# A one-core transformer tower of four sequences: two PSUM banks swapped in a rotation, some PE and DVE steps moved by one place, and the loops over the sequences written out

## The chip, the cores and the metric

The kernel runs on one core of a Trainium2 chip. The metric is the device time of one execution in microseconds (us), and a version's time is the median of its runs. TensorE is called PE here (PEld is its weight load), VectorE DVE, ScalarE ACT, GpSimd POOL and SyncE SP.

## What is computed

Four sequences of 512 tokens go through a token-mixing layer, an attention layer and a feed-forward layer, all in float32. The reference, cut to what matters:

```python
# token layer: e is the one-hot of x, [4, 512, 256]
layer_one = einsum('ts,bsv->btv', pos_embd, e)          # pos_embd: Toeplitz, lower triangular
K, Q = layer_one @ Wk.T, e @ Wq.T
h = where(causal, Q @ K^T, 0) @ (e @ Wv.T) + 0.001
# attention: 16 heads of 16, on the layer norm of h
qkv = layernorm(h) @ qkv_w.T + qkv_b
h = h + softmax(q @ k^T / 4) @ v @ out_w.T + out_b
# feed-forward on the layer norm of h; m1, m2 are products of rows 1 to 16 of it
hid = gelu(x @ W1.T + scale * (x @ m1^T) + b1)          # 1024 wide
h = h + hid @ W2.T + scale * (hid @ m2^T) + b2
```

## The kernel before

The host only lays data out. Each engine has its own program, and semaphores order them by hand. Every fp32 product on PE is made of three passes over high and low parts (`PASSES`), so that most intermediate results are split: ACT copies the high part out of a PSUM bank, DVE subtracts it for the low part.

**Before the first sequence.** SP issues the loads: indices, wq and wk, then the other weights (L231 to L259). PE multiplies wq by wk (L922), ACT and DVE split the result. The token layer of sequence 0 follows: `tok_queries` (L931), `mix_product` (L939, eight matmuls for one half of the vocabulary: four blocks by two parts of the Toeplitz matrix), `ev_product` (L949), and so on up to queries, keys and values. POOL and DVE split the loaded weights meanwhile (L354, L588).

**Maxima.** The softmax needs the maximum of each row. `scores_for_max` (L1023) makes one 128 x 512 block of scores on PE (L1033), 64 of them a sequence, 16 a group of 4 heads; `max_of` on DVE reduces each (L686). `max_bank` says in which bank a block goes: for blocks of number LEAD = 21 and above it is 3 + n % 3. `buffers` says how many of them may be outstanding, so which maximum PE waits for. Blocks 0 to 20 of a sequence are made ahead of its attention, the first 16 of sequence 0 with three banks, between them the token products of sequence 1 (`EV`, `MIX_FIRST`); `keep_busy` are matmuls whose result nobody reads. After the 16 of group g, PE transposes the maxima (`turn_max`, L1040), ACT and DVE split them (`max_high` L451, `max_low` L691), and SP writes them as rows 96 and 97 of the stack of queries (`stack_max`, L287).

**Attention.** 16 steps of four blocks. `scoresT_block` makes one transposed block of scores (L1108), ACT takes its exponential (L503). `weigh_values` (L1119) multiplies a step's four blocks with the values, one step later. Between the blocks stand the score blocks 21 to 63 of the same sequence (`more_scores`), the transposes of the maxima, and from step 10 on the token layer of the next sequence (`between`). Stacks of keys and queries lie in three slots: SP fills the slot of group 3 by `k_rows` and `q_rows` (L270, L279), six DMAs, when scoresT 15 is done. The queries and keys of groups 2 and 3 are `qk_l` 3 and 4, made in banks 2 and 3.

**Feed-forward** (L1274, L1285), beside it blocks 0 to 20 of the next sequence and its products; then the next round.

**Loops.** Each engine has `with eng.Fori(0, B - 1) as b: sequence(b, True)`, a loop of three rounds whose counter is a register, and behind it `sequence(B - 1, False)` in straight code. A wait in the loop compares a semaphore with a value that is computed from the register just before.

The lines of the order around the change:

```python
left = iter(range(LEAD, NG * MG))                       # L1135
if i == 1 and kb == 2 and g + 1 < NG:                   # L1144, in between(s, i)
    turn_max(wait, g + 1)
if (s, i) == (0, 0):                                    # L1181
    wait_next("mix_l", ND)
    wait("qk_l", 4)
if s < LAST:
    more_scores(2 if i == 3 and s in (0, 1, 2, STACK) else 0 if (s, i) == (STACK, 0) else 1)
```

Of the kernel before, what the change touches and what calls it, by code (L numbers as in the profile page):

```python
# [14 lines left out]
P = 128  # L15
B, T = 4, 512
# [3 lines left out]
NT = T // P  # L20
# [29 lines left out]
def tower_kernel(nc, A):  # L50
    ctx = ExitStack()
    with ctx:
# [123 lines left out]
        def max_bank(n, first=False):  # L176


            if n < MG and first:
                return 4 + n % 3  # L180
            if n < FFN_MAX:
                return 5 if n < ONE_BANK else 4 + n % 2
            return 5 if n < LEAD else 3 + n % 3

# [45 lines left out]
        def _(sp):  # L230
            sp.dma_start(idx_row, A["idx"][0].partition_broadcast(P)).then_inc(idx_in, 16)  # L231
            sp.dma_start(idx_col_i[:, :], A["idx_cols"]).then_inc(cols_in, 16)
            sp.dma_start(wstage[:, 3072:3584].rearrange("p (k n) -> p k n", k=ND),
                         A["wq"].rearrange("(k p) n -> p k n", p=P)).then_inc(w_loaded[2], 16)
            sp.dma_start(wstage[:, 3584:4096].rearrange("p (k n) -> p k n", k=ND),
                         A["wk"].rearrange("(k p) n -> p k n", p=P)).then_inc(w_loaded[2], 16)

            sp.dma_start(wstage[:, 0:T], bass.AP(A["v_pad"].tensor, 0, [[1, P], [1, T]])).then_inc(w_loaded[0], 16)
# [80 lines left out]

            with sp.Fori(0, B - 1) as b:  # L320
                sequence(b, True)
# [4 lines left out]
        def _(pool):  # L326
# [74 lines left out]

            with pool.Fori(0, B - 1) as b:
                sequence(b, True)
# [3 lines left out]
        def _(act):  # L407
# [83 lines left out]
            def sequence(b, more):  # L491
# [4 lines left out]
                for s in range(STEPS):  # L496
                    g, kb = s // NT, s % NT
                    for i in range(GH):
                        n = GH * s + i
                        wait("scoresT", n + 1)  # L500
                        if s >= PROBS and i == 0:
                            wait("pv_done", s - PROBS + 1)
                        act.activation(probs_ring[:, s % PROBS, i, :], bank[scoresT_bank(n)], ACT.Exp,  # L503
                                       scale=float(HD) ** -0.5).then_inc(S["exped"], 1)
                        if i == 1 and kb == 2 and g + 1 < NG:
                            max_high(wait, g + 1)
# [53 lines left out]

            with act.Fori(0, B - 1) as b:
                sequence(b, True)
# [3 lines left out]
        def _(dve):  # L566
# [173 lines left out]
            def sequence(b, more):  # L740
# [16 lines left out]
                for n in range(LEAD, NG * MG):  # L757
                    max_of(wait, n)
                    if n % MG == 2 and n > 2 * MG:
                        max_low(wait, n // MG - 1)  # L760
                    if n == 3 * MG - 1:
                        normalise(0)
# [137 lines left out]

            with dve.Fori(0, B - 1) as b:
                sequence(b, True)
# [3 lines left out]
        def _(pe):  # L906
# [20 lines left out]
            def qg_product(wait, j, part):  # L927
# [5 lines left out]
                last.then_inc(S["qg_sum"], 1)  # L933

            def mix_product(wait, j, banks=MIX):
                wait("hot_made", NT)
                for part in range(2):
                    for k in range(NT):
                        last = pe.matmul(bank[banks[j]][:, P * k:T], onehot[:, k, P * j:P * (j + 1)],  # L939
                                         toep[part][:, 0:T - P * k], start=(part == 0 and k == 0),  # L940
                                         stop=(part == 1 and k == NT - 1))
                last.then_inc(S["mix_sum"], 1)

# [79 lines left out]
            def scores_for_max(b, ahead, n, first=False):  # L1023

                g, hd, i = n // MG, n // NT % GH, n % NT
                buffers = 3 if first and n < MG or n >= LEAD else 1 if n < ONE_BANK or n == FFN_MAX else 2
                if n >= buffers:

                    seq_waits(pe, b, ahead)("reduced", n - buffers + 1)
                if n % MG == 0:  # L1030
                    pe.wait_ge(stack_in[g], b * 96 + (ahead * 96 + 96))
                at = T * hd
                pe.matmul(bank[max_bank(n, first)], q_stack[0:80, g % SLOTS, at + P * i:at + P * (i + 1)],  # L1033
                          k_stack[0:80, g % SLOTS, at:at + T], start=True, stop=True).then_inc(S["scores"], 1)
# [36 lines left out]
            for n in range(MG):  # L1071
                scores_for_max(0, 0, n, True)

                if n in (2, 4):
                    second("ev_made", n // 2)
                    ev_product(second, n // 2 + 1, EV_FIRST)
                elif n in (7, 10):
                    j = (n - 7) // 3
                    second("ev_made", ND + j + 1)
                    mix_product(second, j, MIX_FIRST)  # L1080
                else:
                    keep_busy(7, 1)
            turn_max(first, 0)
            scores_for_max(0, 0, MG)
# [10 lines left out]
            def sequence(b, more):  # L1095
# [45 lines left out]
                def between(s, i):  # L1141

                    g, kb = s // NT, s % NT
                    if i == 1 and kb == 2 and g + 1 < NG:  # L1144
                        turn_max(wait, g + 1)
# [25 lines left out]
                for s in range(STEPS):  # L1171
                    g, kb = s // NT, s % NT
                    for i in range(GH):
                        if s == 0 and i < 2:


                            wait_next("ev_made", i + 1)
                        if more and (s, i) == (ATT_STEP + 2, 3):
                            wait_next("att_l", 3)
                        scoresT_block(s, i)  # L1180
                        if (s, i) == (0, 0):  # L1181
                            wait_next("mix_l", ND)
                            wait("qk_l", 4)
                        if s < LAST:
                            more_scores(2 if i == 3 and s in (0, 1, 2, STACK) else 0 if (s, i) == (STACK, 0) else 1)
                        if s >= LAST and i == 2:
# [190 lines left out]

            with pe.Fori(0, B - 1) as b:
                sequence(b, True)
# [44 lines left out]
```

## Time and profile before

| what | us |
|---|---|
| runs | 501.26, 502.16, 509.98 |
| median | 502.16 |
| profiled execution | 501.12 |
| its span, first to last instruction | 499.4 |
| PE, DVE, ACT busy | 470.5, 333.4, 276.2 |

The profile is of one execution, which stands at the lower end of the runs. The time outside the span is 1.7 us. A busy PE is one with an instruction in flight: matmuls are pipelined, so that its busy time also holds waits that are shorter than an instruction. A row of the timeline gives start, duration, engine, line, operation and how many instructions it merges; in brackets, how long the engine was idle before and what ended the idle time. PEclk is the granted clock of PE, 1.00 for 2.4 GHz and 0.5 for 1.2 GHz.

### The profile page before, as it was taken

What the parts mean: (1) busy time and instruction counts of PE and PEld (TensorE: products, weight loads), DVE (VectorE), ACT (ScalarE), POOL (GpSimd) and SP (SyncE); (2) the same over time, 40 slices, a digit from 0 to 9 for tenths busy, and PEclk for the clock granted to TensorE, in tenths of its full rate; (3) what the DMA queues carried; (4) which work ended last, traced back from release to release, by engine and by line L of the source; (5) the groups of instructions that cost most, each with busy time, mean ns of one, the idle gap of its engine ahead of it and who ended that gap; (6) DMA issues with size and microseconds to landing.
All of it is one profiled execution on the core that took longest, in us unless ns stands there. A gap on an engine that the chain in (4) does not pass through costs nothing.

```text
span 499.4 us, 8201 instructions
## 1 busy us (share of the span) xinstructions
PE 470.5 (94%) x2664; PEld 329.5 (66%) x2664; DVE 333.4 (67%) x714; ACT 276.2 (55%) x493; POOL 63.0 (13%) x88
## 2 busy tenths in 40 slices
PE   4989699999999999999999999999999999997994
PEld 2977455575778855575778855575778855435784
DVE  3685878745877888745877888744877887714524
ACT  6664247675354377675354377675354377783440
POOL 4128000000300320000300320000300320001200
PEclk9999969999999999999999999999999999999999
DMA  7527114000350234000350234000350234000001
GB/s 222 190 41 87 43 22 66 3 2 22 71 57 1 42 66 64 1 1 21 71 55 0 41 66 64 1 1 21 71 55 0 41 67 65 3 1 2 0 1 42
DMA packets 14836, 21.12 MB, mean 42 GB/s; under 512 B 3168, under 2 KB 7136, under 8 KB 14816
## 3 DMA queue, kind: packets, MB, share of 16 engines
q1 hardware_dynamic: 14816, 20.87, 23.3%
q8 instruction: 11, 0.18, 0.2%
q14 instruction: 9, 0.07, 0.1%
HBM read 5.92 MB, written 2.10 MB: 16 GB/s over the span
## 4 chain that ended last, share of the span: by engine, by line
PE 77%; DVE 7%; DMA 5%; issue 3%; ACT 3%; SPq 3%; POOL 1%; DVEq 1%; POOLq 0%
PE bank L1108 11%; PE bank L1119 10%; PE bank L1033 10%; PE bank L1274 10%; PE bank L1285 10%; PE bank L913 7%; DMA q_stack<-qk_l 4%; PE bank L1014 4%; DVE row_max L686 3%; PE bank L939 2%; PE bank L949 2%; PE bank L997 2%; PE bank L931 2%; PE bank L1198 2%; SPq L270 1%
## 5 line engine op out<-in xcount | busy, mean ns | idle before, releaser
L686 DVE TENSOR_REDUCE row_max<-bank 128x1 f32<-128x512 f32 x256 | 164.3, 684 | 52.1 <-PE bank L1033 51.0
L503 ACT ACTIVATE probs<-bank 128x512 f32<-128x512 f32 x256 | 138.4, 604 | 72.5 <-PE bank L1108 71.9
L1033 PE MATMUL bank<-k_stack,q_stack 80*128 80x512 f32 x256 | 105.6, 420 | 3.8 <-DVE qk_l L670 1.7
L1108 PE MATMUL bank<-q_stack,k_stack 98*128 98x512 f32 x256 | 101.8, 433 | 0.3 <-ACT probs L503 0.2
L1108 PEld LDWEIGHTS bank<-q_stack,k_stack 98*128 98x128 f32 x256 | 46.5, 193 | 58.8 <-ACT probs L503 38.7
L1119 PE MATMUL bank<-probs,v_ext 128*32 128x512 f32 x512 | 69.0, 612 | 0.7 <-ACT probs L503 0.7
L1033 PEld LDWEIGHTS bank<-k_stack,q_stack 80*128 80x128 f32 x256 | 49.8, 195 | 23.8 <-DVE row_max L686 11.5
L1285 PE MATMUL bank<-w_h,hot 128*128 128x272 f32 x256 | 57.1, 289 | 0.0
L361 POOL TENSOR_TENSOR rstd<-var_eps,minus_half 128x2 f32<-128x2 f32 x16 | 11.7, 730 | 259.6 <-DVE var_eps L637 259.6
L1285 PEld LDWEIGHTS bank<-w_h,hot 128*128 128x128 f32 x256 | 43.6, 189 | 1.2 <-ACT hot L538 0.8
L1285 PE MATMUL bank<-w_l,hot 128*128 128x272 f32 x128 | 36.9, 288 | 0.0
L544 ACT ACTIVATE probs<-bank,b_col 128x512 f32<-128x512 f32 x32 | 21.8, 682 | 25.9 <-PE bank L1280 25.9
L538 ACT ACTIVATE hot<-probs 128x512 fp32r<-128x512 f32 x32 | 20.3, 635 | 21.3 <-PE bank L1285 20.8
L857 DVE TENSOR_TENSOR hot<-probs,hot 128x512 fp32r<-128x512 f32 x32 | 21.9, 684 | 12.6 <-PE bank L1285 11.5
L446 ACT ACTIVATE qk_h<-bank,qk_bias 128x512 fp32r<-128x512 f32 x16 | 10.9, 690 | 27.6 <-PE bank L1014 27.6
L1285 PEld LDWEIGHTS bank<-w_l,hot 128*128 128x128 f32 x128 | 24.2, 189 | 2.2
L395 POOL TENSOR_TENSOR h<-h,b_row 128x256 f32<-128x256 f32 x16 | 11.9, 765 | 103.2 <-PE bank L1285 90.0
L1274 PE MATMUL bank<-xT_h,w_h 128*128 128x512 f32 x64 | 21.9, 418 | 2.6 <-ACT xT_h L441 1.4
L664 DVE TENSOR_TENSOR xT_l<-bank,xT_h 128x512 fp32r<-128x512 f32 x16 | 10.7, 686 | 19.0 <-ACT xT_h L441 19.0
L1119 PEld LDWEIGHTS bank<-probs,v_ext 128*32 128x32 f32 x512 | 10.1, 108 | 18.5 <-ACT probs L503 12.2
L1274 PE MATMUL bank<-xT_h,w_l 128*128 128x512 f32 x64 | 22.1, 396 | 0.0
L1274 PE MATMUL bank<-xT_l,w_h 128*128 128x512 f32 x64 | 19.4, 394 | 0.0
(175 smaller groups left out, 758.5 us busy)
## 6 DMA issues: line engine op xcount, KB each, us to landing
k_stack<-qk_h SPq DMA_DIRECT2D x32, 128.0 KB, 3.9
q_stack<-qk_h SPq DMA_DIRECT2D x32, 128.0 KB, 4.9
k_stack<-qk_l SPq DMA_DIRECT2D x16, 128.0 KB, 4.4
q_stack<-qk_l SPq DMA_DIRECT2D x16, 128.0 KB, 5.3
out_dram<-h SPq DMA_DIRECT2D x16, 128.0 KB, 3.8
probs<-in_idx_dram SPq DMA_DIRECT2D x5, 256.0 KB, 3.3
probs<-in_wqkvT_dram SPq DMA_DIRECT2D x1, 768.0 KB, 6.4
probs<-in_w2T_dram SPq DMA_DIRECT2D x1, 768.0 KB, 9.4
```

The source lines that it names most:

```text
L503: act.activation(probs_ring[:, s % PROBS, i, :], bank[scoresT_bank(n)], ACT.Exp, scale=float(HD) ** -0.5).then_inc(S["exped"], 1)
L538: act.activation(hidT[0][:, k % RING_H, :], gelu[:, k % GELUS, :], ACT.Copy).then_inc(S["hid_h"], 1)
L544: act.activation(gelu[:, k % GELUS, :], bank[UP[k % 3]], ACT.Gelu, bias=b1_col[:, k:k + 1])\
L686: dve.reduce_max(row_max[:, g % 2, at:at + 1], bank[max_bank(n, first)], axis=AX.X)\
L857: dve.tensor_tensor(hidT[1][:, k % RING_L, :], gelu[:, k % GELUS, :], f32(hidT[0][:, k % RING_H, :]), ALU.subtract).then_inc(S["hid_l"], 1)
L913: last = pe.matmul(out, lhs(a, k), rhs(c, k), start=(n == 0), stop=(n == len(passes) - 1))
L1014: last = pe.matmul(bank[QK[n]], wqkvT[a][:, k, P * f:P * (f + 1)], tokT[c][:, k, :], start=(k == 0 and a == 0 and c == 0), stop=(k == ND - ...
L1033: pe.matmul(bank[max_bank(n, first)], q_stack[0:80, g % SLOTS, at + P * i:at + P * (i + 1)], k_stack[0:80, g % SLOTS, at:at + T], start=Tr ...
L1108: pe.matmul(bank[scoresT_bank(n)], k_stack[0:STK, g % SLOTS, T * i + P * kb:T * i + P * (kb + 1)], q_stack[0:STK, g % SLOTS, T * i:T * (i ...
L1119: last = pe.matmul(bank[6][VW * i:VW * (i + 1), :], v_ext[:, kb, GH * g + i, :], probs_ring[:, s % PROBS, i, :], start=(kb == 0), stop=(kb ...
L1274: pe.matmul(bank[UP[k % 3]], w1[a][:, j, P * k:P * (k + 1)], xT[c][:, j, :], start=(n == 0), stop=False)
L1285: last = pe.matmul(bank[SUM[i]][:, 0:WX], hidT[a][:, k % (RING_H, RING_L)[a], P * i:P * (i + 1)], w2[c][:, k, :], start=(k == 0 and n == 0 ...
```

## The change

It has these parts.

- SP issues wq and wk ahead of the two loads of indices.
- Blocks from 21 on rotate over banks 4, 5, 3 instead of 3, 4, 5; blocks 21 and 22 count as having two buffers. The wait for `qk_l` 4 moves from behind scoresT 0 to behind scoresT 2, and ahead of that stands a wait for `qk_l` 3.
- Before the first sequence, each `mix_product` is cut in two halves (one for each part of the Toeplitz matrix), one behind score block 7, 8, 10 and 11; three `keep_busy` are added ahead of `turn_max`, and those behind blocks 8 and 11 go.
- `turn_max(1)` and `max_high(1)` go from behind block 1 to behind block 2 of step 2; `max_low(1)` goes one reduction later on DVE, `max_low(2)` one earlier.
- In step 6, the score blocks go 0, 0, 2, 2 behind the four scoresT instead of 0, 1, 1, 2.
- The five `Fori` are `for b in range(B - 1)`, so that all sequences are straight code with constant waits.

```diff
-            return 5 if n < LEAD else 3 + n % 3
+            return 5 if n < LEAD else (4, 5, 3)[(n - LEAD) % 3]
...
-            sp.dma_start(idx_row, A["idx"][0].partition_broadcast(P)).then_inc(idx_in, 16)
-            sp.dma_start(idx_col_i[:, :], A["idx_cols"]).then_inc(cols_in, 16)
             sp.dma_start(wstage[:, 3072:3584].rearrange("p (k n) -> p k n", k=ND),
                          A["wq"].rearrange("(k p) n -> p k n", p=P)).then_inc(w_loaded[2], 16)
             sp.dma_start(wstage[:, 3584:4096].rearrange("p (k n) -> p k n", k=ND),
                          A["wk"].rearrange("(k p) n -> p k n", p=P)).then_inc(w_loaded[2], 16)
-
+            sp.dma_start(idx_row, A["idx"][0].partition_broadcast(P)).then_inc(idx_in, 16)
+            sp.dma_start(idx_col_i[:, :], A["idx_cols"]).then_inc(cols_in, 16)
...
-            with sp.Fori(0, B - 1) as b:
+            for b in range(B - 1):
                 sequence(b, True)
...
-                        if i == 1 and kb == 2 and g + 1 < NG:
+                        if i == (1 if g else 2) and kb == 2 and g + 1 < NG:
                             max_high(wait, g + 1)
...
-                    if n % MG == 2 and n > 2 * MG:
+                    if n in (2 * MG + 3, 3 * MG + 1):
                         max_low(wait, n // MG - 1)
...
+            def mix_part(wait, j, part, banks):
+                for k in range(NT):
+                    last = pe.matmul(bank[banks[j]][:, P * k:T], onehot[:, k, P * j:P * (j + 1)],
+                                     toep[part][:, 0:T - P * k], start=(part == 0 and k == 0),
+                                     stop=(part == 1 and k == NT - 1))
+                if part:
+                    last.then_inc(S["mix_sum"], 1)
...
-                buffers = 3 if first and n < MG or n >= LEAD else 1 if n < ONE_BANK or n == FFN_MAX else 2
+                buffers = 3 if first and n < MG or n > LEAD + 1 else 1 if n < ONE_BANK or n == FFN_MAX else 2
...
-                elif n in (7, 10):
-                    j = (n - 7) // 3
-                    second("ev_made", ND + j + 1)
-                    mix_product(second, j, MIX_FIRST)
+                elif n in (7, 8, 10, 11):
+                    j, part = divmod(n - 7, 3)
+                    if not part:
+                        second("hot_made", NT)
+                        second("ev_made", ND + j + 1)
+                    mix_part(second, j, part, MIX_FIRST)
                 else:
                     keep_busy(7, 1)
+            keep_busy(7, 3)
             turn_max(first, 0)
...
-                    if i == 1 and kb == 2 and g + 1 < NG:
+                    if i == (1 if g else 2) and kb == 2 and g + 1 < NG:
                         turn_max(wait, g + 1)
...
+                        if (s, i) == (0, 2):
+                            wait("qk_l", 3)
                         if more and (s, i) == (ATT_STEP + 2, 3):
                             wait_next("att_l", 3)
                         scoresT_block(s, i)
                         if (s, i) == (0, 0):
                             wait_next("mix_l", ND)
+                        if (s, i) == (0, 2):
                             wait("qk_l", 4)
-                        if s < LAST:
-                            more_scores(2 if i == 3 and s in (0, 1, 2, STACK) else 0 if (s, i) == (STACK, 0) else 1)
+                        if s == STACK:
+                            more_scores((0, 0, 2, 2)[i])
+                        else:
+                            more_scores(2 if i == 3 and s < 3 else 1)
```

## Rows read from the trace of the kernel before

**Rows 1.** The page: PE's busy time, and PE's granted clock in 40 slices.
```profile
PE 470.5 (94%) x2664; PEld 329.5 (66%) x2664; DVE 333.4 (67%) x714; ACT 276.2 (55%) x493; POOL 63.0 (13%) x88
...
PEclk9999969999999999999999999999999999999999
```

**Rows 2.** Chain that ended last, 0 to 14 us: start us, us, what.
```profile
2.19 4.03 DMA probs<-in_wk_dram
...
6.26 3.40 PE bank L922 x8
```

**Rows 3.** Timeline of SP's queue, 0 to 5 us: its first issue.
```profile
0.80 0.40 SPq L231 DMA_DIRECT2D probs<-in_idx_dram  x1
```

**Rows 4.** Timeline of DVE, 40 to 72 us.
```profile
48.40 1.89 DVE L686 TENSOR_REDUCE row_max<-bank 128x1 f32<-128x512 f32 x3 [0.38 <-PE bank L1033]
50.84 3.08 DVE L686 TENSOR_REDUCE row_max<-bank 128x1 f32<-128x512 f32 x5 [0.55 <-PE bank L1033]
...
59.14 1.40 DVE L670 SCALAR_TENSOR_TENSOR qk_l<-bank,qk_bias,qk_h 128x512 fp32r<-128x512 f32 x2
61.50 0.69 DVE L686 TENSOR_REDUCE row_max<-bank 128x1 f32<-128x512 f32 x1 [0.96 <-PE bank L1033]
...
71.06 1.29 DVE L686 TENSOR_REDUCE row_max<-bank 128x1 f32<-128x512 f32 x2 [1.87 <-PE bank L1033]
```

**Rows 5.** Timeline of PE, 52 to 62 us.
```profile
53.97 0.28 PE L1040 MATMUL bank<-one_r,row_max 128*16 128x128 f32 x1 [1.06 <-DVE row_max L686]
...
60.67 0.79 PE L1033 MATMUL bank<-k_stack,q_stack 80*128 80x512 f32 x1 [1.68 <-DVE qk_l L670]
```

**Rows 6.** Windows: us, then busy time of each engine, PEclk, DMA share, GB/s.
```profile
50.00:60.20 10.20, 6.90 (x27) 3.97 (x25) 8.99 (x16) 2.62 (x5) 0.00 (x0) 1.00 0.11 27
60.20:70.40 10.20, 9.73 (x26) 5.97 (x27) 7.06 (x11) 4.18 (x7) 0.00 (x0) 0.51 0.31 52
...
453.00:463.00 10.00, 7.97 (x47) 6.07 (x45) 6.36 (x21) 2.83 (x5) 1.50 (x2) 1.00 0.01 2
```

**Rows 7.** Timeline of PE, 183 to 186 us, around the second turn_max.
```profile
183.49 0.39 PE L1033 MATMUL bank<-k_stack,q_stack 80*128 80x512 f32 x1
184.20 0.28 PE L1040 MATMUL bank<-one_r,row_max 128*16 128x128 f32 x1 [0.32 <-DVE row_max L686]
```

**Rows 8.** Chain that ended last, 181 to 199 us: stack 3 and score block 48.
```profile
191.80 5.26 DMA q_stack<-qk_l
...
197.19 0.47 PE bank L1033
```

**Rows 9.** The whole chain, longest pieces: weigh_values of step 8 in each sequence.
```profile
96.19 0.99 PE bank L1119 x8
...
208.57 0.99 PE bank L1119 x8
...
321.03 0.99 PE bank L1119 x8
...
433.42 1.00 PE bank L1119 x8
```

**Rows 10.** DMA queues, 100 to 180 us: packets, MB, share of 16 engines.
```profile
q8 instruction: 3, 0.05, 0.3%
```

**Rows 11.** Timeline of DVE, 8 to 17.5 us.
```profile
13.10 2.15 DVE L588 TENSOR_TENSOR wqkvT_l<-probs,wqkvT_h 128x1536 fp32r<-128x1536 f32 x1 [1.37 <-POOL wqkvT_h L354]
...
16.39 0.69 DVE L610 TENSOR_TENSOR tokT_l<-bank,tokT_h 128x512 fp32r<-128x512 f32 x1 [0.54 <-ACT tokT_h L433]
```

**Rows 12.** Timeline of DVE, 175 to 184 us: maxima 21 to 31 of sequence 1.
```profile
176.92 6.07 DVE L686 TENSOR_REDUCE row_max<-bank 128x1 f32<-128x512 f32 x10 [1.09 <-PE bank L1033]
183.45 0.69 DVE L686 TENSOR_REDUCE row_max<-bank 128x1 f32<-128x512 f32 x1 [0.46 <-PE bank L1033]
```

**Rows 13.** Timeline of SP's queue, 54 to 63 us: the last DMA of stack 2.
```profile
61.78 0.61 SPq L279 DMA_DIRECT2D q_stack<-qk_l  x1
```

More of the change, by code:

```diff
@@ L400, in sequence @@
                                            None, ALU.is_equal).then_inc(S["hot_made"], 1)
-            with pool.Fori(0, B - 1) as b:
+            for b in range(B - 1):
                 sequence(b, True)
@@ L559, in sequence @@
                     tok_values(seq_waits(act, b, 2))
-            with act.Fori(0, B - 1) as b:
+            for b in range(B - 1):
                 sequence(b, True)
@@ L899, in sequence @@
                         mix_low(seq_waits(dve, b, 2), j)
-            with dve.Fori(0, B - 1) as b:
+            for b in range(B - 1):
                 sequence(b, True)
@@ L937, in mix_product @@
                 for part in range(2):
[L938 to L942, printed above, removed]
+                    mix_part(wait, j, part, banks)
             def ev_product(wait, i, banks=EV):
@@ L1376, in sequence @@
                         ev_product(wait_later, i)
-            with pe.Fori(0, B - 1) as b:
+            for b in range(B - 1):
                 sequence(b, True)
```

## The prediction

> **What bounds the kernel now.** I read the page's first two parts, then the chain of waits, then the timelines where the chain leaves TensorE (PE), then the DMA view. PE is busy 94% of the span at almost full clock [rows 1], and it works without a pause almost everywhere: a saving is real only where PE waits, or where its clock is low. The chain shows four such places. (1) The start: PE's first instruction waits for wk, issued fourth, at 2.19, landing at 6.22 [rows 2, 3]. (2) The maxima of group 0 before the first sequence: DVE reduces them back to back except for two idle pieces of 0.38 and 0.55 [rows 4]. (3) The entry into the first sequence: PE idles 1.68 us for qk_l [rows 5], DVE then 0.96 us for PE [rows 4], and right afterwards the granted clock is 0.51 for a stretch of 10.2 us; before it PE was busy 6.90 of 10.2 us [rows 6]. (4) In each of the four sequences, PE waits for DVE's maximum at L1040 [rows 7] and for the stack DMA at the first score matmul of group 3 [rows 8].
>
> **The loops, written out.** Removed are register operations and the back edges on five engines; added is code to be fetched. The four sequences show its price, by the mark of one and the same instruction group (weigh_values of step 8) in each: 96.19, 208.57, 321.03 and 433.42 [rows 9]. The second interval is 112.46 us and holds loop code and a taken back edge. The third is 112.39 us: it holds no taken edge, and its last 32 us are the last sequence, straight code already, with the same work up to that step. So register operations and edge are hidden by PE's own work, but for some 0.1 us. As to the fetch: from 100 to 180 us 3 instruction packets stand on q8 [rows 10] and 3 on q14 beside them, while the same view of 180 to 290 us has no instruction row, so the loop's later rounds fetch nothing. Yet the first interval, with those fetches in it, is 112.38 us. I take 0 for both costs, bounds -0.3 and +0.3 a sequence.
>
> The Trainium skill (Runtime: NRT & Kernel Launch, Instruction fetch mechanics) says that a taken branch to code outside the two-page window has to fetch its page before it goes on. By it the two taken back edges would cost a fetch each. The trace disagrees, with 0.07 us between the interval that has a taken edge and the one that has none; it is a rival below.
>
> **The start.** wq and wk go ahead of the two index loads. From the first issue at 0.80 to wk's, the fourth, at 2.19 [rows 2, 3] is 0.46 each, and two of them go: wk is issued and lands about 0.9 us earlier, and PE's L922 with it. Later links don't move: DVE's split of wqkvT starts at 13.10 after POOL and ends at 15.25 wherever PE is, and the two mix_low come behind it, the second at 16.39 [rows 11]. Queued back to back (DVE starts such operations 0.60 apart, five in 3.08 us with 0.68 for the last [rows 4]) the two would start at 15.17 and 15.77, so 0.62 is what is kept. The index loads land some 0.9 later; their one-hots were made before the split of g_mat, which waits for L922's end at 9.66 [rows 2]: hidden, and DVE has time to spare until then. Bounds 0 and 0.9; I take 0.6.
>
> **Halved mixing products.** mix_product is 1.2 us of PE between two score matmuls (eight matmuls); DVE has three banks of work at 0.60 each, so it runs dry: 0.38 + 0.55 idle [rows 4], and about 0.08 of start-up each. With four halves of 0.6 us, each score follows the one before by 0.85 us at four places against DVE's 0.60: a lag of 0.25 each, of which the ready banks cover the first two. Remains some 0.4 of the 1.05: gain 0.65, bounds 0 and 1.05. The second half's lateness delays only mix_low, which lies behind the maxima. The three added keep_busy take 0.7 us of PE ahead of turn_max, where PE idled 1.06 [rows 5]: free; without that idle time they would cost up to 0.7.
>
> **Bank order.** Scores 21 and 22 move to banks 4 and 5, and the wait for qk_l 4 moves behind two of them. Before, DVE finished qk_low(3) at 60.54 and started max 21 at 61.50 [rows 4]. Now score 21 needs only max 19 to be reduced, and lies ready; DVE follows its qk_low at 0.60: 60.40. Gain 61.50 - 60.40 = 1.10; bounds 0.5 and 1.1. New is the wait for qk_l 3 ahead of scoresT 2 and for qk_l 4 behind it; behind them on PE is score 23, which DVE needs only 1.2 us after max 21 starts. In the loop the wait is satisfied long before; nothing changes.
>
> **The clock.** From max 21 to max 31 DVE needs 71.06 - 61.50 = 9.56 us in the first sequence at clock 0.51, and 183.45 - 176.92 = 6.53 in the second at full clock [rows 4, 6, 12]: 3.03 us. In the stretch before the fall PE now gets 3 keep_busy, and scores 21, 22 and scoresT 1 are no longer held back: six matmuls of 0.23, one keep_busy fewer, so 6.90 + 1.2 = 8.1 us of busy time in a stretch that is itself 1.7 us shorter. The last sequence has 7.97 busy in 10.0 us with a clock of 1.00 [rows 6]. So I take the fall as gone. What is late next is stack 2: its last DMA is issued at 61.78 [rows 13] and would land 5.26 later as the one of [rows 8], at 67.04, now 1.25 earlier (0.6 + 0.65, as qk_l 4 moves by these): 65.8, plus 0.14 to PE. Score 32 is due with max 31, at 61.50 - 1.25 - 1.10 + 6.53 = 65.68. So 0.2 is given back: 2.83. Bounds 0 and 3.03.
>
> **turn_max(1) one block later.** PE stood at L1040 until 184.20, for max 31, which DVE started at 183.45 [rows 12]; the last matmul before it was issued at 183.49 and holds PE for 0.23: 0.48 lost [rows 7]. Now scoresT 10 and score 33, 0.23 us each, go there, and the transpose still comes at 184.20. PE gains 0.45 in each of 4 sequences: 1.8, bounds 0 and 1.9. In exchange max_low(1) stands one reduction later on DVE (+0.2 net), and SP's stack_max(1), done at 187.8 before, ends by 188.0; the next in SP's queue, k_rows(3), waits for scoresT 15 anyway, three SP issues of k and two of q before 191.80 [rows 8], so at about 188.6 before and 188.1 now. All that hangs on that DMA shifts with PE.
>
> **Group 3's first score one block later.** The stack lands at 197.06, PE takes score 48 at 197.19 [rows 8]. After: turn_max(2) and scoresT 26 are done in the wait, then 48 and 49. But DVE must reduce 48 before score 51 gets its bank: 48's issue + 0.5 + 0.70 + 0.05 = 1.25 us, where 51 came 1.36 us after 48 before. DVE is the next limit, so PE gains only 0.1 a sequence: 0.4, bounds 0 and 4 x 0.35.
>
> **Sum.** 0.6 + 0.65 + 1.10 + 2.83 + 1.8 + 0.4 + 0 = 7.38. The profiled execution took 501.12 (span 499.4 and 1.7 around it): 493.7. The runs shown are 501.26, 502.16 and 509.98, median 1.0 above the profiled one; I add 0.3 for such spread: 494.0. The change is 1.6% of 502.16, and about 2% is what a measurement of this kernel tells from no change.
>
> **Rivals.**
> A. The clock falls all the same. For: it fell with 6.90 busy, and where a stretch begins may differ by run (one run took 509.98). Against: the added work. The other terms stay: 494.0 + 2.8 = 496.8. Chance 0.18.
> B. Slower: PE starves for code. In 80 us, 3 packets of q8 took 0.3% of 16 engines' time [rows 10], 0.003 x 16 x 80 / 3 = 1.3 us each. Straight code fetches 3 x 112.4 / 80 = 4.2 in each of sequences 1 and 2: if none is ahead of PE, 8.4 x 1.3 = 10.9 us, so 504.9. It decides from the point where PE's pending work is shorter than 1.3 us. Against: the first interval had fetches in it and was not longer. Chance 0.04.
> C. Back edges do cost a fetch that the view doesn't show: two times 1.3 us more gained, 491.4. Against: the 0.07 us above. Chance 0.04. The rule of the Trainium skill named above is of this kind.
> D. The moved waits only move: score 33 stands behind the same maxima, DVE is the limit of steps 0 to 2, so the 1.8 and 0.4 fall away: 496.2. For: DVE reduces without pause there. Against: it idles 0.46 before max 31 [rows 12], so it isn't the limit at that point. Chance 0.12.
> E. Start, halves and fourth place all give their upper bounds (0.3 + 0.4 + 1.0): 492.3. Chance 0.08.
> The forecast keeps 0.54, with 493 to 495.5 as its own spread.
>
> **How the numbers follow.** 491.2 to 498.0 holds the forecast, A, C, D and E, less the cases that combine A with D. Below 492.1 (2% under 502.16) lie C, half of E and a piece of the forecast's tail: 0.19. Slower by over 2%, above 512, asks for fetch stalls beyond B's: 0.02. B at 504.9 counts as within 2%. The rest is 0.79.
>
> **What would show it.** Right: PEclk without a fall near 50 to 70 us; L922 at 5.4 instead of 6.26; DVE's max 21 about 0.6 behind its second qk_low; the mark of 208.57 near 202.3 (5.2 + 0.55 for the first sequence, 0.55 for the second), and 111.9 between marks instead of 112.4; no idle time at L1040 in the third step; instruction packets all through 180 to 400 us with no idle time beside them. Wrong: a clock of 0.5 anywhere after 10 us, rounds over 112.4 us, or PE idle time released by nothing.

## The result, and the profile after

The change made the kernel 1.1% faster: 496.23 us in the median of 4 runs (495.29 to 498.96), against 502.66 of the kernel before (501.26 to 509.98, 4 runs); the ratio is 0.9886, interval 0.9841 to 0.9932, which doesn't reach 1. The ratios leave out a run that is over 1.5% above the fastest of its kernel, as the 509.98 here. The profiled execution took 498.96 us, its span is 497.2 us. An execution of the same kernel profiled later took 495.33 us; it is called the second execution here, and the two differ above all in PE's clock.

The page of the profiled execution:

```profile
span 497.2 us, 7214 instructions
...
PE 473.4 (95%) x2665; PEld 330.4 (66%) x2665; DVE 333.0 (67%) x714; ACT 275.0 (55%) x493; POOL 62.7 (13%) x88
...
PEclk9999979999999999999999999999999999999998
...
q8 instruction: 21, 0.34, 0.3%
```

The sixth slice still has a fall, 0.7 where [rows 1] show 0.6. The same slices of the second execution have none. The windows of [rows 6] in the two, first the profiled one (us, then PE, PEld, DVE, ACT and POOL, then PEclk, DMA share, GB/s):

```profile
50.00:60.20 10.20, 8.94 (x39) 5.94 (x37) 9.31 (x17) 2.71 (x6) 0.00 (x0) 1.00 0.12 29
60.20:70.40 10.20, 9.79 (x28) 5.01 (x28) 7.84 (x13) 5.05 (x9) 0.00 (x0) 0.67 0.31 51
...
63.50:70.30 6.80, 6.80 (x20) 3.57 (x20) 4.45 (x8) 2.97 (x5) 0.00 (x0) 0.50 0.30 34
```

and the second:

```profile
50.00:60.20 10.20, 8.77 (x35) 5.33 (x33) 9.32 (x16) 3.10 (x6) 0.00 (x0) 1.00 0.11 27
60.20:70.40 10.20, 9.84 (x44) 4.62 (x44) 9.46 (x18) 6.04 (x12) 0.00 (x0) 1.00 0.31 52
```

PE is busier ahead of the entry than before (8.8 to 8.9 of 10.2 us, against 6.90), and then stays at 2.4 GHz, or falls to 1.2 GHz for 6.8 us instead of 10.2. The fall begins 3.3 us later than before. In the stretch that ends where it begins, PE of the profiled execution was busy 8.56 us:

```profile
53.28:63.52 10.24, 8.56 (x29) 4.46 (x29) 9.58 (x17) 3.13 (x7) 0.00 (x0) 1.00 0.22 56
```

DVE from 40 to 69 us in the second execution, against [rows 4]:

```profile
43.55 7.54 DVE L685 TENSOR_REDUCE row_max<-bank 128x1 f32<-128x512 f32 x12 [6.08 <-PE bank L1036]
51.26 2.48 DVE L685 TENSOR_REDUCE row_max<-bank 128x1 f32<-128x512 f32 x4 [0.17 <-PE bank L1036]
...
58.96 1.40 DVE L669 SCALAR_TENSOR_TENSOR qk_l<-bank,qk_bias,qk_h 128x512 fp32r<-128x512 f32 x2
60.28 6.06 DVE L685 TENSOR_REDUCE row_max<-bank 128x1 f32<-128x512 f32 x10
...
66.79 2.48 DVE L685 TENSOR_REDUCE row_max<-bank 128x1 f32<-128x512 f32 x4 [0.46 <-PE bank L1036]
```

One idle piece of 0.17 is left of 0.38 and 0.55, the 0.96 behind the second qk_l is gone, and ten maxima take 6.06 us without a pause. Around the second `turn_max`, PE no longer waits (timeline of PE, 179 to 185 us, second execution; L1043 is the old L1040, L1036 the old L1033, L1114 the old L1108):

```profile
179.59 0.39 PE L1036 MATMUL bank<-k_stack,q_stack 80*128 80x512 f32 x1
179.84 0.28 PE L1043 MATMUL bank<-one_r,row_max 128*16 128x128 f32 x1
180.19 0.74 PE L1036 MATMUL bank<-k_stack,q_stack 80*128 80x512 f32 x2
180.86 1.06 PE L1125 MATMUL bank<-probs,v_ext 128*32 128x512 f32 x8
...
184.93 0.50 PE L1114 MATMUL bank<-q_stack,k_stack 98*128 98x512 f32 x1
```

The transpose has no bracket, where [rows 7] had 0.32. The four marks of [rows 9], from the chain of the second execution:

```profile
91.51 0.99 PE bank L1125 x8
...
203.80 0.99 PE bank L1125 x8
...
315.77 1.00 PE bank L1125 x8
...
427.68 0.99 PE bank L1125 x8
```

They lie 4.68, 4.77, 5.26 and 5.74 us ahead of those before; with 0.05 behind the last, that is the 5.79 us between 501.12 and 495.33. The intervals are 112.29, 111.97 and 111.91, against 112.38, 112.46 and 112.39.

### The profile page after: what moved, and what is told of

It is laid out like the page before. It is cut to its first block, busy times and chain, and to the rows that moved or that the text cites. A ratio compares the mean times of both kernels' runs of the same rounds, so it can differ in the third digit from the quotient of the medians.

```text
span 497.2 us, 7214 instructions
## 1 busy us (share of the span) xinstructions
PE 473.4 (95%) x2665; PEld 330.4 (66%) x2665; DVE 333.0 (67%) x714; ACT 275.0 (55%) x493; POOL 62.7 (13%) x88
## 4 chain that ended last, share of the span: by engine, by line
PE 83%; DVE 9%; ACT 3%; issue 2%; DVEq 1%; DMA 1%; POOL 1%; SPq 0%
PE bank L1114 13%; PE bank L1125 13%; PE bank L1036 11%; PE bank L1285 10%; PE bank L1296 10%; PE bank L912 7%; DVE row_max L685 4%; PE bank L1017 4%; PE bank L936 3%; PE bank L930 2%; PE bank L952 2%; PE bank L1000 2%; PE bank L1209 2%; PE bank L1138 1%; PE bank L1291 1%
## 5 line engine op out<-in xcount | busy, mean ns | idle before, releaser
L1036 PE MATMUL bank<-k_stack,q_stack 80*128 80x512 f32 x256 | 106.3, 421 | 1.9 <-DVE row_max L685 1.0
L1114 PE MATMUL bank<-q_stack,k_stack 98*128 98x512 f32 x256 | 100.8, 432 | 0.5 <-ACT probs L502 0.2
L1114 PEld LDWEIGHTS bank<-q_stack,k_stack 98*128 98x128 f32 x256 | 46.1, 191 | 58.8 <-ACT probs L502 35.4
L1036 PEld LDWEIGHTS bank<-k_stack,q_stack 80*128 80x128 f32 x256 | 48.8, 192 | 23.6 <-DVE row_max L685 15.4
L445 ACT ACTIVATE qk_h<-bank,qk_bias 128x512 fp32r<-128x512 f32 x16 | 10.9, 690 | 27.6 <-PE bank L1017 27.6
```

The costliest lines, as they stand in the source:

```text
L1114: pe.matmul(bank[scoresT_bank(n)], k_stack[0:STK, g % SLOTS, T * i + P * kb:T * i + P * (kb + 1)], q_stack[0:STK, g % SLOTS, T * i:T * (i ...
```

## The experiments

Edits are against the kernel after, unless said otherwise; a ratio is against the kernel before on the same chip. The table of landmarks comes from each profiled execution: DVE's maxima 0, 15, 21 and 31 of sequence 0, and the distance from scoresT 12 of one sequence to that of the next. "Fall" is how long the granted clock was 0.5 between 59 and 76 us.

| kernel | profiled us | max 0 | 0 to 15 | 15 to 21 | 21 to 31 | rounds 1, 2, 3 | fall |
|---|---|---|---|---|---|---|---|
| before | 501.12 | 43.15 | 10.09 | 8.26 | 9.56 | 112.40, 112.40, 112.43 | 10.2 |
| before, loops written out | 502.91 | 44.60 | 10.10 | 8.16 | 9.76 | 112.66, 112.32, 112.30 | 10.2 |
| after, profiled | 498.96 | 44.68 | 9.48 | 7.22 | 8.60 | 112.41, 112.00, 111.98 | 6.8 |
| after, second execution | 495.33 | 43.55 | 9.51 | 7.22 | 6.51 | 112.29, 112.00, 111.90 | none |
| loops kept | 498.11 | 46.38 | 9.49 | 7.22 | 6.52 | 112.04, 112.00, 112.07 | none |
| indices first | 497.5 | 43.23 | 9.49 | 7.22 | 8.37 | 112.51, 112.00, 111.99 | 6.8 |
| products whole | 502.23 | 44.48 | 10.11 | 7.22 | 9.11 | 112.36, 112.00, 112.23 | 13.7 |
| no three keep_busy | 497.56 | 45.56 | 9.49 | 7.22 | 6.52 | 112.39, 111.96, 112.05 | none |
| old bank order | 499.93 | 43.48 | 9.49 | 8.15 | 9.78 | 112.60, 111.97, 112.02 | 10.2 |
| old turn_max(1) | 503.06 | 45.37 | 9.48 | 7.22 | 9.10 | 112.74, 112.29, 112.35 | 13.7 |
| old step 6 | 502.77 | 45.97 | 9.50 | 7.22 | 9.11 | 112.37, 112.03, 111.98 | 13.7 |
| three blocks in step 6 | 506.44 | 46.74 | 9.50 | 7.21 | 8.60 | 113.97, 113.40, 113.44 | 6.8 |
| more keep_busy | 496.62 | 43.89 | 9.49 | 7.50 | 6.51 | 112.37, 112.50, 111.99 | none |
| better start | 495.60 | 43.57 | 9.49 | 7.25 | 6.52 | 112.41, 111.94, 111.99 | none |

**The loops, from both sides.** The loops kept in the kernel after, and written out in the kernel before:

```diff
-            for b in range(B - 1):
+            with sp.Fori(0, B - 1) as b:
...
-            for b in range(B - 1):
+            with pe.Fori(0, B - 1) as b:
```

> The changed kernel with its five loops kept (Fori), all else as changed. Theory (register operations and back edges are hidden, fetches too): the same time as the changed kernel within 0.3%, 496; a round between the marks of step 8 takes 112.0 us, as in the changed kernel's profile (111.99). Rival (the straight code gives the gain): 500 to 502, rounds of 112.4. Rival (fetches cost): faster than the changed kernel by 1 us or more.

498.11 us in 9 runs, ratio 0.9901 (0.9863 to 0.9939).

> The kernel before with only its loops written out. Theory: ratio to before 1.000 within 0.003, rounds of 112.4 us, some 20 instruction packets on q8 instead of 11. Rival (straight code gives the gain): ratio 0.99, rounds of 112.0. Rival (fetches cost): ratio over 1.003.

This one is the kernel before with the five `Fori` as `for b in range(B - 1)` and nothing else: 503.15 us in 12 runs, ratio 1.0020 (0.9981 to 1.0058). So the loops carry none of the gain. The rounds tell more than the medians. Written out, rounds 2 and 3 are 0.08 to 0.13 shorter than before, and round 1 is 0.26 longer. Between after and after with its loops, round 1 differs by 0.25 (112.29, 112.04), round 2 not at all. That lies at one place, behind the attention of sequence 0 (DVE, 124 to 127 us, kernel after, profiled execution):

```profile
125.14 0.74 DVE L790 BATCH_NORM_STATS2 stats<-h 128x6 f32<-128x256 f32 x2
126.32 0.25 DVE L634 BATCH_NORM_AGGREGATE mean_var<-stats 128x2 f32<-128x6 f32 x2 [0.43 <-issue]
```

and with the loops kept (DVE, 124 to 126.5 us):

```profile
124.66 0.74 DVE L790 BATCH_NORM_STATS2 stats<-h 128x6 f32<-128x256 f32 x2
125.47 0.25 DVE L634 BATCH_NORM_AGGREGATE mean_var<-stats 128x2 f32<-128x6 f32 x2
```

DVE idles 0.43 us, and the profile shows nothing that it waits for. PE feels it at the next place where it needs DVE (PE, 128.6 to 130.2 us, profiled execution):

```profile
128.62 0.28 PE L912 MATMUL bank<-wqkvT_h,tokT_l 128*128 128x256 f32 x1
129.11 0.44 PE L1242 MATMUL bank<-one_r,xn 128*128 128x128 f32 x2 [0.21 <-DVE xn L647]
```

Set against the same instructions of the next round, L1242 is 0.37 late. All 12 profiled executions with straight code have this pause of 0.43 at this instruction in sequence 0, the two with loops don't. In all twelve an instruction packet on q14 starts 0.67 to 0.69 us behind the pause's end. That ties the pause to the straight code, but it isn't a fetch that DVE is seen to wait for: the packet comes after the pause, the last one on q14 lies over 50 us ahead of it, and none on q8 runs during it. What DVE waits for stays open.

Round 3 of the kernel before holds no taken back edge, and written out it is shorter too (by 0.13, where round 2 with its edge has 0.08). So the tenth of a microsecond isn't shown to be the price of the edge.

**The same kernel again**, to see what its clock does.

> The changed kernel once more, for its clock. Theory: the time of a run follows from how long PE's clock is at half: in the four runs so far 498.96, 496.81, 495.65 and 495.29 go with mean clocks of 0.989, 0.994, 0.996 and 0.997. Expected: a profile whose first rise of the clock and whose fall near 60 us lie elsewhere, or that has no fall, and a time of 493.5 + 0.5 x the time at half clock. If the time does not follow the clock, the spread has another cause.

498.71 us in 11 runs (495.33 to 500.90), ratio 0.9926 (0.9896 to 0.9956). Over these and the four runs of the result, the time mostly follows the mean granted clock of the span: 495.3 to 495.9 at 0.996 or 0.997, 497.4 to 500.1 at 0.989 or 0.990, 499.2 to 500.9 at 0.981 to 0.983; the two left are 496.81 at 0.994 and 498.71 at 0.993. The slope of 0.5 us that was expected for each us at half clock is too steep. It would put the runs at 0.981 to 0.983, 17 to 19 us at half clock, at 502 to 503; and in the profiles 6.8 and 10.2 us of half clock at the entry cost 2.1 and 3.05. The kernel before reached at most 0.988 in the 94 runs beside these experiments, and none took less than 501.05.

**The start.** The index loads go first again:

```diff
+            sp.dma_start(idx_row, A["idx"][0].partition_broadcast(P)).then_inc(idx_in, 16)
+            sp.dma_start(idx_col_i[:, :], A["idx_cols"]).then_inc(cols_in, 16)
             sp.dma_start(wstage[:, 3072:3584].rearrange("p (k n) -> p k n", k=ND),
...
-            sp.dma_start(idx_row, A["idx"][0].partition_broadcast(P)).then_inc(idx_in, 16)
-            sp.dma_start(idx_col_i[:, :], A["idx_cols"]).then_inc(cols_in, 16)
```

> The changed kernel with the index loads first again, as before. In the changed kernel PE's first product starts at 4.3 instead of 6.3, but POOL's first weight split starts at 9.6 to 10.3 instead of 8.6 to 9.4 and score block 0 comes at 43.1 to 46.0 instead of 42.7 to 44.2. Theory (the new order delays the later weight loads and stretches the start's half clock, so it gains nothing): POOL's first split before 9.5, block 0 no later than 43.1 with an undisturbed clock, time equal to the changed kernel's or up to 1 us less. Rival (the prediction's: 0.6 us gained by the order): block 0 at 43.7, time 0.6 us more. Rival (loads land by chance): no difference beyond the spread of 1 us.

497.32 us in 6 runs, ratio 0.9874 (0.9821 to 0.9927): no slower than the new order, and the intervals overlap too far to say more. Max 0 comes at 43.23. Over all profiles it comes at 43.15 to 44.60 in the five with the old order (mean 43.69), at 43.48 to 46.74 in the nine with the new (mean 45.13). Three views bear on it. The chain of the kernel after, 0 to 12 us, has the index column where wk was [rows 2]:

```profile
2.30 4.52 DMA idx_col_i<-in_idx_cols_dram
...
6.85 0.19 DVE idx_col L575
...
7.17 0.88 DVE hot L567 x2
8.05 1.05 DVE hot L571 x4
9.10 0.68 DVE g_mat_l L592 x2
...
9.82 2.70 PE bank L930 x5
```

PE, 0 to 12 us:

```profile
4.25 3.78 PE L921 MATMUL bank<-probs 128*128 128x256 f32 x8 [4.25 <-DMA probs<-in_wk_dram]
9.82 1.22 PE L930 MATMUL bank<-hot,g_mat_h 128*128 128x512 f32 x2 [1.79 <-DVE g_mat_l L592]
```

POOL, 9 to 15 us:

```profile
9.96 0.62 POOL L353 TENSOR_SCALAR toep_h<-probs 128x512 fp32r<-128x512 f32 x1 [5.49 <-DMA probs<-in_wvT_dram]
```

and POOL with the indices first:

```profile
8.91 0.62 POOL L353 TENSOR_SCALAR toep_h<-probs 128x512 fp32r<-128x512 f32 x1 [4.45 <-DMA probs<-in_wvT_dram]
```

wk's products start 2.0 us earlier (4.25 against 6.26), but the one-hots now wait for indices that land at 6.82. wvT, sixth in the queue in either order, takes 6.6 us from issue to landing in the new one and 5.3 in the old (6.3 to 7.6 in the nine profiles with the new, 5.3 to 6.1 in the five with the old); why, when the loads ahead of it are the same five in another order, stays open. POOL's first split starts at 9.6 to 10.9 in all nine profiles with it, at 8.6 to 9.4 in all five with the old, and wqkvT's split, from which every later link hangs, moves with it. Last, the first pair of L930 takes 1.22 us, where it takes 0.73 with the indices first, and 0.74 in the second execution. It is the time of 1.2 GHz, which is read from the durations: this profile lists a granted clock from 15.7 us on only, the second one from 8.7. In six of the nine profiles with the new order the clock rises and falls again at about 11 us, in four of them at 32 us too, for 3.4 us in most; in none of the five with the old order does it do so before 60 us. In the new order PE stands idle for 1.8 us between the products of wk and L930 (the bracket), before 0.9. The two effects can be told apart in part. The three profiles with the new order and without an early fall have max 0 at 43.48, 43.55 and 44.68, mean 43.90, within the spread of the old order; the six with one have a mean of 45.75. So most of the later mean is the clock, and the loads by themselves cost 0.2 to 0.4, which five and three executions hardly tell from nothing.

**Halved products**, whole again:

```diff
-                elif n in (7, 8, 10, 11):
+                elif n in (7, 10):
...
-                    mix_part(second, j, part, MIX_FIRST)
+                    mix_part(second, j, 0, MIX_FIRST)
+                    mix_part(second, j, 1, MIX_FIRST)
```

> The changed kernel with mix_product whole again, behind blocks 7 and 10 (keep_busy behind 8 and 11 stays out). Theory: DVE's maxima 0 to 15 take 10.1 us between their starts as before (53.24 - 43.15) instead of 9.5, everything after is 0.55 later, the time is 0.55 us more at the same clock. Rival (halves gain nothing, the missing keep_busy did): 9.5 us.

501.12 us in 10 runs, ratio 0.9928 (0.9885 to 0.9970). Max 0 to max 15 goes from 9.48 to 10.11, and DVE's timeline has both old pauses, 0.39 and 0.55. The halves are worth 0.6.

**The three keep_busy** ahead of `turn_max(0)` taken away:

```diff
-            keep_busy(7, 3)
```

> The changed kernel without the three keep_busy ahead of turn_max(0). Theory: they cost nothing and serve the clock only: max 15 to max 21 take the same 7.2 us, but the clock falls near 60 us in more of the runs than with them (mean clock 0.988 and less more often). Rival (the bank order alone keeps the clock): clocks as in the changed kernel. Rival (they cost time): max 15 to 21 shorter by up to 0.2 us.

499.52 us in 12 runs (495.92 to 504.04), ratio 0.9912 (0.9877 to 0.9947), its clock between 0.978 and 0.997. Max 15 to max 21 takes 7.22 as with them, so they cost nothing. Whether they help the clock stays open. The profiled execution without them has no fall at the entry (it has two earlier, at 11 and 31 us), but only 1 of the 12 runs has a mean clock of 0.994 or more, against 5 of the 15 of the kernel after. That leans to the theory, and is too little to decide.

**The old bank order** with its waits:

```diff
-            return 5 if n < LEAD else (4, 5, 3)[(n - LEAD) % 3]
+            return 5 if n < LEAD else 3 + n % 3
...
-                buffers = 3 if first and n < MG or n > LEAD + 1 else 1 if n < ONE_BANK or n == FFN_MAX else 2
+                buffers = 3 if first and n < MG or n >= LEAD else 1 if n < ONE_BANK or n == FFN_MAX else 2
...
-                        if (s, i) == (0, 2):
-                            wait("qk_l", 3)
```

The wait for `qk_l` 4 goes back behind scoresT 0.

> The changed kernel with the old bank order 3, 4, 5, its buffers and the wait for qk_l 4 behind scoresT 0. Theory: max 15 to max 21 take 8.2 us as before (61.50 - 53.24) instead of 7.2, so 1.0 us more, and PE idles 1.7 us ahead of block 21, so that the clock falls near 60 us in most runs: 3 us more in these, median 4 us over the changed kernel's. Rival (the three keep_busy alone hold the clock): 1.0 us more only.

501.31 us in 12 runs, ratio 0.9938 (0.9904 to 0.9973). Max 15 to max 21 goes from 7.22 to 8.15. The clock of all 12 runs is 0.979 to 0.986, none as high as with the new order at its best, and the profiled execution has the fall of 10.2 us, although the keep_busy are there. A fall in every run fits that, as it does the kernel before; only the profiled ones show it. The median is 2.6 over the 498.71 of the kernel after, not 4 as expected, because the clock falls in most runs of that one too. The windows say what PE did before the fall:

```profile
50.00:60.20 10.20, 7.42 (x29) 4.50 (x28) 9.32 (x16) 2.62 (x5) 0.00 (x0) 1.00 0.11 27
...
60.50:70.70 10.20, 10.20 (x28) 6.23 (x29) 6.72 (x10) 4.40 (x8) 0.00 (x0) 0.50 0.31 51
```

7.42 us busy against 8.77 and 8.94 with the new order. So the bank order gives its own 1.0 us and, when the clock holds, three more.

**turn_max(1) in its old place:**

```diff
-                    if i == (1 if g else 2) and kb == 2 and g + 1 < NG:
+                    if i == 1 and kb == 2 and g + 1 < NG:
                         turn_max(wait, g + 1)
```

The same for `max_high`, and `max_low` as before.

> The changed kernel with turn_max(1), max_high(1), max_low(1) and max_low(2) at their old places. Theory: a round takes 112.35 us as before instead of 112.00, with 0.48 lost at the second transpose of the maxima, so the time is 1.4 us (4 x 0.35) over the changed kernel's at the same clock. Rival D of the prediction (the moved wait only moves): 112.0.

500.56 us in 10 runs, ratio 0.9903 (0.9863 to 0.9944). Rounds 2 and 3 are 112.29 and 112.35 against 112.00 and 111.98: 0.29 and 0.37 a round.

**Step 6, a wrong edit and the right one.** The kernel that ran first isn't the one that was meant: it makes three score blocks in step 6, where the kernels before and after both make four.

```diff
-                            more_scores((0, 0, 2, 2)[i])
+                            more_scores((0, 1, 0, 2)[i])
```

> The changed kernel with step 6's score blocks 0, 1, 1, 2 again. Prediction: 0.1 us more a round, 112.1. What the traces say so far: from scoresT 12 to scoresT 40 a round took 22.84 us before (33.24 - 10.40) and takes 22.87 in the changed kernel (32.90 - 10.03), so the move gave nothing: 112.0. Rival (it saves the 0.35 of the stack's wait): 112.35.

502.96 us in 10 runs, ratio 0.9964 (0.9921 to 1.0007), rounds 2 and 3 at 113.40 and 113.44. It says nothing on the move, but it shows what a block costs that comes late: block 63 falls into step 10, and the chain leaves PE for it (chain, 192 to 230 us):

```profile
212.03 0.25 PE bank L1036
...
212.30 0.69 DVE row_max L685
213.00 0.17 DVE inv_sum L747
...
213.19 0.44 DVE xn L749
...
213.76 0.27 PE bank L1043
214.03 1.48 PE bank L912 x6
```

1.4 us a round: the last transpose of maxima (L1043) stands behind that block, and also behind the attention output of group 1, which DVE normalises (`inv_sum`, `xn`) only after it. The edit that was meant is `(0, 1, 1, 2)`:

> The changed kernel with step 6's score blocks 0, 1, 1, 2 as in the kernel before (the run called old_48 had 0, 1, 0, 2, one block fewer than meant). Prediction: 112.1 a round. From the traces (22.84 us from scoresT 12 to 40 before, 22.87 in the changed kernel): 112.0, the move gave nothing, because score 51 waits for DVE in either order. Rival (it saves the 0.35 of the stack's wait): 112.35.

499.24 us in 10 runs, ratio 0.9898 (0.9852 to 0.9945). Rounds 2 and 3 are 112.03 and 111.98, against 112.00 and 111.98: the move of group 3's first score is worth nothing.

**Holding the clock.** Indices first, more keep_busy where PE idles ahead of the entry, and one product of full length behind L921:

```diff
+            pe.matmul(bank[2][:, 0:D], wq[:, 0, 0:P], wk[:, 0, :], start=True, stop=True)
...
+            keep_busy(2, 4)
             first("tokT_l", 1)
...
-            keep_busy(7, 3)
+            keep_busy(7, 6)
             turn_max(first, 0)
...
-                keep_busy(7, 1)
+                keep_busy(7, 3 if n in (MG + 1, MG + 3) else 1)
...
+                        if b == 0 and s == 0:
+                            keep_busy(7, (0, 1, 0, 2)[i])
```

> The changed kernel with the index loads first, and with keep_busy matmuls wherever PE idled before the second step of sequence 0: one product more behind L921, four behind the first turn_tok, three more ahead of turn_max(0), two more behind blocks 17 and 19, three in step 0. Theory (what is left of the change's spread and of its distance to 495.3 is PE's half clock in the first 70 us): no fall of the clock in nearly all runs, mean clock 0.994 to 0.997, median 495.5, against 497.3 to 498.7 for the changed kernel and its old load order. Rival (the falls have another cause, or the added matmuls delay the path): median 497 or more.

496.59 us in 6 runs (495.92 to 497.06), ratio 0.9839 (0.9790 to 0.9889), all clocks 0.994 to 0.998: it holds. Two pieces cost more than they should. Six keep_busy are too many ahead of `turn_max(0)`: max 15 to max 21 is 7.50, against 7.22. And round 2 took 112.50, by the chain, 181 to 187 us:

```profile
180.45 2.39 DVE row_max L685 x4
182.84 0.20 DVE neg_max_l L690
...
183.11 0.56 SPq L286
...
183.71 2.36 DMA q_stack<-neg_max_l
...
186.12 0.50 PE bank L1116
```

scoresT 16 waits for the maxima of group 1 in the stack, which `turn_max(1)` in its new place leaves almost without slack: in this execution the DMA took 2.36 us, and 0.5 us of PE went with it. The delay isn't chance. A fetch of code, an instruction packet on q8, starts at 183.58 beside this DMA (DMA queues, 183.5 to 184.5 us):

```profile
q8 instruction: 1, 0.02, 5.5%
```

In the 14 traces together there are 448 of these DMAs of maxima. None of the 378 without a packet of q8 beside them took over 1.87 us, and each of the 33 that took longer, up to 2.6, has one. The other 37 with a packet beside them took no longer than usual; in most of these it starts well ahead of the DMA. The kernels with loops have such pairs too, in the first round (99.27 us in the kernel before). That the fetch slows the DMA is read from this pairing; no run moves a packet.

**Better start** is that kernel without the extra product, with five keep_busy instead of six, and `max_low(1)` one reduction earlier:

```diff
-                    if n in (2 * MG + 3, 3 * MG + 1):
+                    if n in (2 * MG + 2, 3 * MG + 1):
```

> more_keep without the extra product behind L921 (it ran at half clock and put L931 0.35 us later), with two instead of three keep_busy added ahead of turn_max(0) (three put it 0.28 later), and with max_low(1) one reduction earlier, because in more_keep's trace scoresT 16 waited 0.54 us for stack_max(1), whose DMA is issued just when PE gets there. Theory: 0.6 us less than more_keep, median 496.0, mean clock 0.994 to 0.998, rounds of 112.0 without outliers. Rival: without the extra product the clock falls at 11 and 31 us in some runs, median 496.6 or more.

495.79 us in 6 runs (495.50 to 497.57), ratio 0.9844 (0.9789 to 0.9900), clocks 0.997 and 0.998. PE from 50 to 70.4 us:

```profile
50.00:60.20 10.20, 10.12 (x42) 6.57 (x40) 9.28 (x16) 3.11 (x6) 0.00 (x0) 1.00 0.11 27
60.20:70.40 10.20, 9.84 (x45) 5.22 (x45) 9.46 (x18) 5.70 (x12) 0.00 (x0) 1.00 0.31 52
```

It is the fastest median of the study; its best run (495.50) is like the best of the kernel after (495.29). What it gains is that the clock holds in every run. Four of the six took 495.5 to 496.0; the other two took 497.29 and 497.57 at the same clock, for which no trace is on record, so that clock isn't all of the spread. Its interval overlaps that of the kernel after, so that it is ahead of the kernel before is shown, and ahead of the kernel after likely.

## Why the prediction was right, and where it was not

The forecast of 494.0 was 2.2 us under the median of the result, and its range held it. There is luck in that: the mean clock was 0.994 or more in three of those four runs, and in only two of the 11 later ones, whose median of 498.71 lies above the range, as does the median of all 15, 498.08. The sum went against the profiled execution before and assumed that the clock holds, so it is compared with the second execution: 5.79 us gained where the sum had 7.38.

- **The start: the step failed, with its sign.** It was priced at +0.6 on the ground that later links don't move, the split of wqkvT above all. It moved by about 1 us, with the landing of wvT, and max 0 comes 0.40 later. wk did land earlier, by 2.0 instead of 0.9. The step counted whom a faster wk lets go on, and took the landings of all loads behind the index loads as fixed. Nor did it see the clock: the executions differ by 3 us in max 0, and the -0.40 of this pair is less than that spread, so that 0.6 was not gained is surer than the sign.
- **Halved products:** 0.58 (10.09 - 9.51), predicted 0.65; back in place, the whole product costs 0.63. Right.
- **Bank order:** 1.04 (8.26 - 7.22), predicted 1.10; undoing it 0.93. Right.
- **The clock:** 3.05 (9.56 - 6.51) where it holds, predicted 2.83; the 0.2 for stack 2 did not appear. But it does not always hold: of the nine profiles with the new bank order and no keep_busy beyond the change's, three show no fall at the entry and six do, and only 5 of the 15 runs of the kernel after have a mean clock of 0.994 or more. Rival A is what most runs do: it was priced at 496.8 with 0.18 and deserved more than that. The step took 8.1 us busy of 10.2 as enough, from one stretch that had held at 7.97 of 10.0; PE was busy 8.56 of the 10.24 us ahead of the fall in the profiled execution, and the clock fell all the same. That one stretch held says little of another. Of the work that the step counted, the new bank order is what the runs show to matter (without it none of 12 runs had a mean clock over 0.986); for the keep_busy they leave it open.
- **turn_max(1):** the idle time went as forecast, and rival D, that it only moves, is refuted. Its size is 0.29 to 0.37 a round in place of 0.45, and the slack of scoresT 16 went with it, which the step did not see: it followed SP's queue to stack 3, not to the first use of the rows it had just written.
- **Group 3's first score:** 0 instead of 0.1 a round.
- **The loops:** 0 in sum, as taken, but of two parts: rounds 2 and 3 shorter by about 0.1 each, round 1 longer by 0.25 with one pause of DVE. This is why the first interval is 112.29, not 111.9. The second mark is at 203.80, and not near 202.3 as forecast: 1.0 of the 1.5 us is the start, the pause some 0.3. Rival B, PE waiting for code at 10.9 us, did not come: the fetches doubled as said (q8 from 11 to 21 packets), and from 72 to 480 us PE has no pause over 0.08 us without a releaser. What is seen beside them is small, one pause of DVE of 0.43 whose cause is open, and DMAs of maxima that take up to 0.8 longer beside a packet. Rival C is refuted: round 2, which lost a taken edge, gained 0.08, not 1.3, and the written-out loops stand at 1.0020. The Trainium skill (Runtime: NRT & Kernel Launch, Instruction fetch mechanics) has a taken branch wait for a fetch where its target is not in the window of two pages. No such fetch is seen here: q8 and q14 of the kernel before have no packet from 164 to 392 us, and both of PE's taken edges, one 112.4 us after the other, lie in between. Whether the loop's start was still in that window, or the rule doesn't hold for it, the runs don't tell.
- **The sum.** Start -0.40, halves 0.58, banks 1.04 and clock 3.05 make the 4.27 by which max 31 is earlier (71.06 - 66.79). The first turn_max adds 0.41 to the first mark (4.68), the three rounds 0.09, 0.49 and 0.48. So 1.0 of the missing 1.6 us is the start; the pause of DVE, the size of turn_max and the nothing of step 6 are 0.3 to 0.4 each (an estimate from the intervals), and the loops' later rounds and the 0.2 of stack 2, not given back, make up for some of it.
- **The 0.3 for spread** was of the wrong kind. The spread of this kernel is mostly its clock: 496.23 in 4 runs, 498.71 in 11 later ones.

## What to carry to other kernels

Where one stretch decides between two clock levels, a median is a mixture: read the mean granted clock beside each run's time, and compare executions at the same clock, before a part of a change is credited. When a load is moved ahead, follow every load behind it to its first user; the one that was fed earlier may not be the one on the path. A wait that is removed by issuing later (turn_max) spends the slack of the next user of the same result: look for it, and give the engine in between its work earlier.

## What the runs showed of the hardware

- A sequence that is run again from a loop is not fetched again: the kernel before has no instruction packet from 164 to 392 us. Its round 2, with a taken back edge, is 0.08 us longer than straight code, and round 3, with none, 0.13. Straight code has 21 packets on q8 in 497 us, against 11, and from 72 to 480 us PE has no pause over 0.08 us that nothing released.
- The fall of the clock at the same place lasts 6.8 us in some executions, 10.2 or 13.7 in others. The 6.8 us between 63.5 and 70.3 us cost DVE's maxima 21 to 31 2.1 us (8.60 against 6.51), the 10.2 us one 3.05.
- The same small DMA of maxima took 2.36 us from issue to landing in one execution, and 1.8 in the median of the kernel after. All 33 of 448 that took over 1.87 us have an instruction packet on q8 beside them. Half a microsecond decides whether PE waits.
